# Graph attention on 8 cores: five adjacency slots, an evenly spread lead, and x in 4 KB runs

### Which function is being tuned?

```python
# x (6144, 512) f32, adj (6144, 6144) int32 of 0/1, W (8, 512, 64), a1, a2 (8, 64)
h = einsum('ni,hif->hnf', x, W)
s1 = einsum('hnf,hf->hn', h, a1); s2 = einsum('hnf,hf->hn', h, a2)
scores = leaky_relu(s1[:, :, None] + s2[:, None, :], 0.2)
scores = where(adj[None] > 0, scores, -9e15)
att = softmax(scores, axis=-1)
out = elu(transpose(einsum('hnm,hmf->hnf', att, h)).reshape(N, 512))
return layernorm(x + out, axis=-1)
```

### Which lines change?

The adjacency buffer gets two more slots, in a new tensor `adj_more`; slots 0 and 1 lie in `work` and slot 2 in `s1_b`, as before. `bytes_made` spreads the four tiles of lead over all of stage one, one per eight tiles, instead of one per three tiles from tile 15 on up to four; all 48 conversions now lie in the loop. The host lays x out by chunk, partition, k and node, so that a chunk is one contiguous run of 4 KB on each of 128 partitions, where it was four runs of 1 KB on each. The size of a scratch buffer for dynamic DMA is set to 1024.

```diff
-def build(nc, x_t, x_own, adj_own, adj_t, w, a1, a2, out):
+def build(nc, x_c, x_own, adj_own, adj_t, w, a1, a2, out):
...
-    D, N = x_t.shape
+    CHUNKS, _, KT, CK = x_c.shape
+    D, N = KT * P, CHUNKS * CK
...
-    ASLOTS = 3
+    ASLOTS = 5
...
+            adj_more = sb("adj_more", [P, ASLOTS - 3, R], f32)
...
             def adj_in(m):
                 at = m % ASLOTS
+                if at >= 3:
+                    return adj_more[:, at - 3, :].bitcast(i32)
                 return (s1_b[:, 1, :] if at == 2 else work[:, at * R:(at + 1) * R]).bitcast(i32)
...
-                return 0 if m < XS else min(m - XS + 1 + min(max(m - 12, 0) // 3, XS - 1), MT)
+                return 0 if m < XS else min(m - XS + 1 + (m - XS + 1) // 8, MT)
...
-                    sp.dma_start(x_in[:, c % XIN], x_t[:, c * CK:(c + 1) * CK].rearrange("(k p) n -> p k n", p=P)) \
-                        .then_inc(x_loaded[c % XIN], 16)
+                    sp.dma_start(x_in[:, c % XIN], x_c[c]).then_inc(x_loaded[c % XIN], 16)
...
-    nc = bacc.Bacc("TRN2", target_bir_lowering=False, num_devices=1)
+    nc = bacc.Bacc("TRN2", target_bir_lowering=False, num_devices=1, dynamic_dma_scratch_size=1024)
...
-            "x_t": np.ascontiguousarray(np.concatenate([x[at:], x[:at]]).T), "x_own": np.ascontiguousarray(x[at:at + rows]),
+            "x_c": np.ascontiguousarray(np.concatenate([x[at:], x[:at]]).reshape(-1, 256, x.shape[1] // 128, 128).transpose(0, 3, 2, 1)),
+            "x_own": np.ascontiguousarray(x[at:at + rows]),
```

More of the change, by code:

```diff
@@ L23, in build @@
     P = 128
-    D, N = x_t.shape
+    CHUNKS, _, KT, CK = x_c.shape
+    D, N = KT * P, CHUNKS * CK
     R = x_own.shape[0]
     H, F = a1.shape
-    KT, MT, J = D // P, N // P, R // P
+    MT, J = N // P, R // P
     SLOPE, EPS, NEG_BIG = 0.2, 1e-5, 9.0e15
@@ L30, in build @@
     PAIR = 2 * F1
-    CK = 256
-    CHUNKS, TPC = N // CK, CK // P
+    TPC = CK // P
     XIN, XS = 3, 5
@@ L978, in _ @@
                             sp.wait_ge(h_made, m)
-                        sp.dma_start(x_sb[:], x_t[:, m * P:(m + 1) * P].rearrange("(k p) n -> p k n", p=P)).then_inc(x_in, 16)
+                        sp.dma_start(x_sb[:], x_c[m // TPC, :, :, m % TPC * P:(m % TPC + 1) * P]).then_inc(x_in, 16)
                         sp.wait_ge(h_read, m + 1)
```

### What does the profiler show before the change?

One profiled execution on the slowest core, in us unless ns is written; L12 is line 12 of the kernel. 1 busy time (PEld: TensorE's weight loads), 2 busy tenths in 40 slices (PEclk: granted clock), 3 DMA queues, 4 the chain that ended last, 5 costly groups with the idle time before them and its releaser, 6 DMA issues.

```text
span 466.9 us, 13418 instructions; the slowest of 8 cores (456.7 to 466.9 us)
## 1 busy us (share of the span) xinstructions
PE 415.5 (89%) x5607; PEld 332.7 (71%) x5607; DVE 426.4 (91%) x809; ACT 350.6 (75%) x496; POOL 67.7 (15%) x81
## 2 busy tenths in 40 slices
PE   2879998959999989999999999999999999999900
PEld 0335444424444469999999999999999999999900
DVE  2788998769999799999999999999999999999992
ACT  4134544357777549999989999999999999999720
POOL 0000000000000022205431041041041041040010
PEclk9989999979999999999999999999999999999965
DMA  8738788787775010100100000100100430000003
GB/s 170 232 110 263 235 242 274 212 254 229 247 238 174 1 35 2 36 1 3 37 2 3 36 3 2 36 1 4 37 1 3 101 72 2 4 1 3 2 0 139
DMA packets 28769, 40.25 MB, mean 86 GB/s; under 512 B 7664, under 2 KB 20000, under 8 KB 28704
## 3 DMA queue, kind: packets, MB, share of 16 engines
q1 hardware_dynamic: 28704, 39.35, 28.7%
HBM read 37.75 MB, written 1.60 MB: 84 GB/s over the span
## 4 chain that ended last, share of the span: by engine, by line
DVE 38%; PE 15%; issue 6%; ACT 4%; POOLq 1%; DVEq 0%; POOL 0%
PE psum L919 14%; DVE pos L567 11%; DVE sign L548 8%; DVE neg L573 5%; DVE ring L602 4%; DVE big L582 3%; ACT sign L393 3%; DVE big L596 2%; DVE work L611 2%; DVE vn L640 1%; POOLq L76 1%; DVE stats L647 1%; DVE work L620 1%; PE psum L866 1%; ACT vn L421 1%
## 5 line engine op out<-in xcount | busy, mean ns | idle before, releaser
L393 ACT ACTIVATE sign<-s_b,s2p 128x768 int8<-128x768 f32 x294 | 250.0, 922 | 11.3 <-DVE pos L567 8.8
L919 PE MATMUL psum<-ring,pos 128*128 128x130 f16 x2304 | 162.9, 219 | 5.6 <-POOL ring L336 3.7
L919 PE MATMUL psum<-vn,neg 128*128 128x130 f16 x2304 | 161.8, 220 | 0.0
L844 PE MATMUL psum<-w_hl,ring 128*128 128x512 f16 x576 | 138.3, 392 | 12.4 <-DVE ring L487 10.6
L919 PEld LDWEIGHTS psum<-ring,pos 128*128 128x128 fp8e4 x2304 | 139.6, 97 | 11.3 <-issue 7.7
L919 PEld LDWEIGHTS psum<-vn,neg 128*128 128x128 fp8e4 x2304 | 138.2, 98 | 0.0
L844 PEld LDWEIGHTS psum<-w_hl,ring 128*128 128x128 f16 x576 | 54.1, 100 | 76.4 <-ACT ring L361 10.6
L567 DVE SCALAR_TENSOR_TENSOR pos<-sign,near 128x768 uint32<-128x768 uint32 x96 | 91.0, 948 | 0.5 <-ACT sign L393 0.5
L336 POOL COPY ring<-w_hl 128x16 f16<-128x16 f16 x48 | 32.5, 692 | 188.3 <-PE psum L919 179.5
L548 DVE TENSOR_SCALAR sign<-s_b,s2p 128x768 uint8<-128x768 f32 x90 | 58.9, 654 | 0.0
L371 ACT ACTIVATE vn<-big 128x512 f16<-128x512 f32 x48 | 30.1, 628 | 34.8 <-DVE big L520 34.6
(11 more groups left out here) (78 smaller groups left out, 232.3 us busy)
## 6 DMA issues: line engine op xcount, KB each, us to landing
vn<-in_x_t SPq DMA_DIRECT2D x24, 512.0 KB, 5.5
work<-in_adj_t SPq DMA_DIRECT2D x32, 384.0 KB, 4.5
s_b<-in_adj_t SPq DMA_DIRECT2D x16, 384.0 KB, 4.5
s_b<-s_rows SPq DMA_DIRECT2D x8, 384.0 KB, 3.4
vn<-in_x_own SPq DMA_DIRECT2D x6, 256.0 KB, 5.4
out_y<-neg SPq DMA_DIRECT2D x2, 768.0 KB, 4.1
vn<-in_w SPq DMA_DIRECT2D x4, 256.0 KB, 6.9
vn<-in_a SPq DMA_DIRECT2D x2, 256.0 KB, 9.7
```

The lines of the kernel that those rows point to most:

```text
L393: last = nc.scalar.activation(sign[:, s % SIGNS, t, :], s1_b[:, h % 2, :], ACT.Sign, bias=s2p[:, 0, g * G + t, h:h + 1])
L844: last = nc.tensor.matmul(psum[:, h_bank(m), :], x_hl[:, m % XS, xh, k, :], w_hl[:, wh, k, :], start=k == 0 and n == 0, stop=k == KT - 1 a ...
L919: last = nc.tensor.matmul(acc_of(h, j, side), mask[:, s % RING, t, j * P:(j + 1) * P].bitcast(f8), values, start=first and j == rows[0], s ...
```

### What were the times without the change?

| | |
|---|---|
| time, median of 3 runs (range) | 483.14 us (467.97 to 483.65) |
| profiled execution: time, span of its slowest core | 468.75 us, 466.9 us |
| spans of its 8 cores | 456.7 to 466.9 us |
| TensorE, weight loads, VectorE, ScalarE, GpSimd busy | 89%, 71%, 91%, 75%, 15% of the span |
| moved by DMA | 40.25 MB, mean 86 GB/s |

### What happened to the run time?

Faster: a run takes 1.7% less time than it did.

The kernel after took 460.0 us in the median of 10 runs (459.25 to 487.6). The ratio after to before is 0.983, with a 95% interval of 0.981 to 0.986: 1.7% faster. The profiled execution took 459.85 us; its cores' spans are 452.7 to 458.1 us, where they were 456.7 to 466.9 us.

A forecast was written before the change was run, and what follows sets the result against it. It took VectorE and TensorE to bound stage one from 100 us, transfers from 60 to 100 us; 467 minus 9.3 us adjacency waits and half a microsecond for x, plus one for TensorE, about 458, plus 2: 460 us, range 452 to 476.

The forecast's parts named there:

- VectorE's waits for adjacency: Stage one, core 4: VectorE's waits for adjacency tiles, 6.5 + 2.8 us, would be removed; 9.3 us in the sum.
- its own sum: Whole kernel: 467 minus 9.3 us, half a microsecond more off, one given back: about 458 us span, 460 us time.
- its chances: Whole kernel: faster by over 2% 0.45, within 2% 0.48, slower by over 2% 0.07.
- the catch-up: Stage one: three-slot adjacency buffer gains four tiles between tiles 15 and 24 as x arrives; spreading asks 9/8, not 4/3.
- two tiles more of lead time: Stage one adjacency loads: five slots give about 5.5 us more to land in, against a median landing of 4.5 us.
- longer runs: Stage one, x loads: may shorten the 5.5 us transfer of 512 KB and free the queue; no other worth.
- a floor: Whole kernel: the best core's span before, 456.7 us, was called close to the least possible.
- The sum's microsecond that TensorE would take back: Stage one: one microsecond of the gain given back to TensorE, nearly full on the good cores too.
- The risk it named: Stage one: deeper adjacency prefetch on the one queue delays x, ScalarE then TensorE wait; about 476 us.

### Why was the prediction wrong in its base and its cause, and where it held?

**The time and its base.** The prediction took the 466.9 us span of the slowest core, subtracted about 9 us of VectorE's waits for adjacency, and came to 458 us of span and 460 us. Measured were 458.1 us and 460.0 us. But it gave 460 us beside a median before of 483.14 us, from which it is a fall of 4.8%, and never said that its own sum is a fall of 9 us from the profiled execution's 468.75 us, 1.9%. The kernel became 1.7% faster (1.4 to 1.9%). The failed step is the base: the sum started from one profiled execution, and the median it would be read against, 14 us longer, was not put beside it. In its chances the largest, 0.48, lay on a change within 2%, which is what its sum gives and what came. That the span came out at 458.1 us is luck in part: the sum was made for core 4, which ended at 454.9 us, and 458.1 us belongs to core 5, the last of the eight to reach its tenth node tile, at 57.2 us.

**What bounds the stage.** Right: stage one waited for transfers between 60 and 100 us. After the change VectorE works 38.8 of these 40 us on core 4, where it worked 30.4, and TensorE 40.0, where it worked 32.9. Stage two takes 274.7 us before and after on core 4 and starts 11.9 us earlier.

**The main cause.** The measured gain comes from VectorE's waits for adjacency tiles, 2.9 to 9.3 us per core before and none after, and they went because five slots let a load be issued five conversions ahead. Each core gained what it had waited, within 1.8 us: from the tenth node tile of stage one to the first matmul of stage two, core 4 gained 9.9 us for 9.3 us of waits, core 3 gained 6.5 for 6.9, and core 5 gained 1.9 for 2.9. On core 4 conversions come 2.25 us apart, so that three slots give a load 6.8 us to land and five give 11.3 us, while the worst load took 12.7 us. With five slots alone the kernel took 0.985 of the time, and up to 5.5 us of waits were left on a core; with the slots and either of the two other parts, 0.982 and 0.984 and at most 1.5 us. With everything but the slots it took 0.989, and 1.8 to 4.0 us of waits stayed on every core.

**Where it went wrong: the catch-up.** The prediction put the loss down to timing, three slots catching up four tiles between tiles 15 and 24 while x arrives. With the catch-up spread evenly and nothing else the kernel took 0.995, and with the old catch-up put back into the change it took 0.982, as good as the whole. The even lead is not what paid; beside the five slots it costs half a microsecond of stage one (101.0 us from the tenth tile on with it, 100.5 without). The prediction set two tiles more of lead time against a median landing of 4.5 us; the median would have fitted into three slots. It was the tail that didn't fit, and the longest waits followed one load on the same queue, head 0's row of s1 read into 128 partitions: with that load cut to one partition, the kernel before alone took 0.990.

**Where it went wrong: the layout.** It gave longer runs one way to help, a shorter transfer of x that frees the queue. With the layout alone x landed no sooner (medians of 5.1 to 6.7 us over the cores, against 5.3 to 6.3), yet this kernel took 0.9915, a larger gain than the even lead's; how is open. Beside the slots and the lead its share can't be told from zero (0.984 without it, 0.983 with it), so the parts' gains don't add: 1.5, 0.5 and 0.85% make 2.85%, and the whole is 1.7%, since all three draw on the same waits.

**Where it went wrong: the floor.** It called the best core's 456.7 us close to a floor. Four cores are now under it, the best at 452.7 us, and the core that had it waited 2.9 us for adjacency too; its own span is now 458.1 us, since it reached the tenth tile at 57.2 us, where it was 54.8. Core 4 gained 12.0 us, more than its 9.3 us of adjacency waits, because it was 2 us ahead at the tenth tile already; behind it, its waits for x (6.5 us) and the lower clock of TensorE (0.72 in 10 us behind the longest wait) leave less than a microsecond over the adjacency waits. The sum's microsecond that TensorE would take back is not seen on core 4. The slowest core's gain is 8.8 us only because another core is now the slowest.

**The risk it named** didn't come: deeper adjacency prefetch on the one queue did not delay x. ScalarE's waits for x on core 4 after 20 us fell from 6.5 us to none. The order of issue fits this: an adjacency load without a free slot holds up the loads of x behind it, and core 4's queue stood 50.7 us for slots after the change, where it had stood 98.2 us. With five slots alone, the waits for x were 0 to 4.4 us per core, where they had been 4.5 to 8.3.

### What carries over to other kernels?

Size a prefetch by the long landings of its stage, not by the median: divide them by the spacing of the consumer. Here 12.7 us over 2.25 us gives between five and six slots; five alone still left a wait of 5.0 us behind a load of 15.0 us, and more than five were not tried. On a queue that is issued in order, a load that waits for a slot also holds up loads that don't need one. The Trainium skill's "Trainium Kernel Development and Optimization", Best Practices, says "Double-buffer for performance". Here three buffers left up to 9.3 us of waits per core, and five, with the other two parts, left none; the measurement decides for more than two. When a wait for a load is long, look at what was issued right before it on its queue, and state a forecast as a ratio to the run that its rows come from.

### What did the runs show of the hardware that was not expected?

One row of 3 KB read into 128 partitions held back the loads behind it more than 128 rows of 3 KB from another tensor did: with only this exchanged, the kernel before took 0.994 (0.991 to 0.997) of its time, and its longest wait fell from 6.2 to 3.7 us. The adjacency load that was issued behind this row and a load of x landed after 12.7 us in one kernel and 15.0 us in another, against medians of 4.5 and 7.2 us. The Trainium skill's "DMA: Bandwidth & Descriptors", Queues, rings and completion order, says that each DMA engine consumes a ring's descriptors in order; the trace agrees, as far as the load that waits is the one that was issued behind the row.

What spreads the cores now lies at the start. They reach the tenth tile between 52.4 and 57.2 us, take 101.0 to 101.1 us from there to stage two, and 299 to 300 us from there to the end. From 30 to 40 us core 5 (span 458.1 us) and then core 3 (452.7 us) show, in the kernel after,

```profile
30.00:40.00 10.00, 9.17 (x49) 4.08 (x50) 8.50 (x19) 5.55 (x11) 0.00 (x0) 0.83 0.75 260
```

```profile
30.00:40.00 10.00, 9.90 (x83) 5.02 (x81) 9.86 (x24) 4.79 (x11) 0.00 (x0) 1.00 0.72 241
```

49 matmuls at a granted clock of 0.83 on the slower core, 83 at 1.00 on the faster. The clock alone doesn't order the cores: core 4 shows 0.83 there too, and its span is 454.9 us. What a steadier start would bring was not tried.
